# Convolution Toeplitz blocks by transposes of expanded filter rows, in four chunks, and ten reset sweeps

### What is the reference?

```python
# 1. depthwise convolution, 51 x 51, padding 25, of the group-normed x (a group is one channel)
weight = weight_comp[:, IDX_MAP].reshape(C, 1, 51, 51) + kpe   # 13 x 13 values per channel, spread over
x = x + conv(group_norm(x), weight)                            # the offsets by coarse distance groups
# 2. attention over 256 tokens of width 32, with a mask from spikes
t = tokens(x); u = layernorm(t)
cur = u @ Ws + bs
for s in range(256):                     # per sample
    mem = exp(-0.1) * mem + cur[s]
    spike = mem >= 1
    mem = 0 if spike else mem
mask[i, j] = (j in window of i, or j % 16 == 0, or j < 4) and any sample spiked at j
t = t + softmax(mask(q k^T * scale)) v @ Wo + bo
# 3. 33 steps, of which one operation, picked by token 0, runs attention and/or a small FFN, or nothing
t = t + steps(layernorm(t))
```

### What was edited?

The host lays the filter out as `wx[(x', c8), chunk, group, x]` and `kx[(x', c8), k, x]`, both loaded whole. `filter_rows` adds them to rows `filt` of the full filter for 8 channels (a chunk), VectorE for chunks 0 and 1, GpSimd for 2 and 3. A Toeplitz block is then a transpose of 8 neighbouring rows; four transposes fill a PSUM bank, ScalarE and VectorE copy banks in turn. Convolution and token matmuls of a chunk stand between the Toeplitz blocks of the others. 20 matmuls without use stand at the start. The decay factors of the first sweep come from the currents, and a block of sweeps has 10 instead of 12.

```diff
-LIF_ITERS = 12
+LIF_ITERS = 10
+        TBANK = (4, 0, 7)
+        CBANK = (1, 2, 1, 2)
+        WARM = 20
+        TOEP = "AD" * (NE // 2)
+        def filter_rows(ck, eng, tensor_tensor, done):
+            eng.wait_ge(s_wx, 16)
+            eng.wait_ge(s_kx, 16)
+            a = 0
+            for i in range(NQ):
+                n = sum(group_of(k - HW + 1) == i for k in range(NB))
+                tensor_tensor(filt[:, ck, a:a + n, :], kx[:, a:a + n, :],
+                              wx[:, ck, i:i + 1, :].broadcast_to([P, n, HW]), ALU.add).then_inc(done, 1)
+                a += n
...
-            sp.dma_start(w81[:, :], d["w81"]).then_inc(s_w81, 16)
-            sp.dma_start(constb[:, :], d["constb"]).then_inc(s_cb, 16)
+            sp.dma_start(flat(wx[:, :, :, :]), d["wx"]).then_inc(s_wx, 16)
...
-                sp.dma_start(toepk[y * HW:(y + 1) * HW, :, :], shifted).then_inc(s_kpe, 16)
...
+            for ck in (2, 3):
+                filter_rows(ck, pool, nc.gpsimd.tensor_tensor, s_filtP)
...
-            for e in range(NE):
...
-                for i in range(3):
-                    mm = pe.matmul(st.bank(e)[:, :], rowsel[:, a0 * HW:(a0 + YH) * HW],
-                                   flat(gtab[:, 1 if e < YH else 0, i, :, :]), start=(i == 0), stop=(i == 2))
+            pe.wait_ge(s_zero, 1)
+            for i in range(WARM):
+                pe.matmul(bank[0][:, 0:2 * P], ones256[:, 0:P // 2].bitcast(BF16), ones256[:, :].bitcast(BF16), start=True, stop=True)
+            def toeplitz(ck):
+                for i in range(NT):
+                    n = ck * NT + i
+                    done = NQ * (ck % 2) + 1 + group_of(4 * i + 3 + YH - 1 - 15)
+                    pe.wait_ge(s_filtD if ck < 2 else s_filtP, done)
+                    if n >= TRING:
+                        pe.wait_ge(s_toepA if TOEP[n - TRING] == "A" else s_toepD, count(TOEP[n - TRING], TOEP[:n - TRING + 1]))
+                    for u in range(4):
+                        a0 = 4 * i + 3 - u
+                        mm = pe.transpose(bank[TBANK[n % TRING]][:, u * P:(u + 1) * P], flat(filt[:, ck, a0:a0 + YH, :]), ident)
+                    mm.then_inc(s_toep, 1)
...
+            toeplitz(0)
+            # mean of the input (bank 3), as before
+            toeplitz(1)
+            # residual x of half 1 (L583), as before
+            pe.wait_ge(s_xc, NH)
+            convolve(0)
+            toeplitz(2)
+            # variance sums
+            convolve(1)
+            # their pairing
+            toeplitz(3)
+            to_tokens(0)
+            convolve(2)
+            to_tokens(1)
+            convolve(3)
+            to_tokens(2)
+            to_tokens(3)
...
+            # ScalarE
+            act.dma_start(flat(kx[:, :, :]), d["kx"]).then_inc(s_kx, 16)
+            act.dma_start(ident, d["identf"]).then_inc(s_id, 16)
+            copy_toep(0)
+            copy_toep(1)
+            # squares of the centred input
+            copy_toep(2)
+            # vhalf, square root, wait for rstd
+            scale_conv(0)
+            copy_toep(3)
+            scale_conv(2)
...
+            # VectorE
+            for ck in (0, 1):
+                filter_rows(ck, dve, nc.vector.tensor_tensor, s_filtD)
+            copy_toep(0)
+            # centring of the input
+            copy_toep(1)
+            copy_toep(2)
+            # rstd
+            scale_conv(1)
+            copy_toep(3)
+            # block weights and step table, as before
+            scale_conv(3)
...
+            link(nc.vector.tensor_scalar(dec[0][:, 1:S + 1], cur[:, :], 1.0, DECAY, ALU.is_lt, ALU.mult))
             sweeps()
```

More of the change, by code:

```diff
@@ L28 @@
 NP13 = 13
+C8 = 8
+NCK = C // C8
+NB = 2 * HW - 1
 NOPS, NSTEPS, HID = 19, 33, 128
@@ L47, in group_of @@
     return 4 + (q if o >= 0 else -q)
-def bf16_bits(a):
-    return (np.asarray(a) * 0x3F80).astype(np.uint16)
 def constants():
@@ L74, in constants @@
     rank = np.tile(NOPS - np.arange(NOPS, dtype=np.float32), (P, 1))
-    c = {"constf": np.concatenate([ident, blk.reshape(P, -1), col.reshape(P, -1), same.astype(np.float32),
+    c = {"constf": np.concatenate([blk.reshape(P, -1), col.reshape(P, -1), same.astype(np.float32),
                                    pick.reshape(P, -1), stepcode, rank], axis=1)}
@@ L82, in constants @@
     c["maskc"] = np.ascontiguousarray(m).reshape(P, NH * S)
[L84 to L97, removed]
+    c["identf"] = ident
     return c
@@ L107, in sem @@
             return ctx.enter_context(nc.semaphore(name))
-        NB = 2 * HW - 1
-        constf = sb("constf", [P, P + NG * C + NG * B + P + GB * B + NSTEPS + NOPS])
-        constb = sb("constb", [P, P + 2 * NB * 8 + NB * HW], U16)
+        constf = sb("constf", [P, NG * C + NG * B + P + GB * B + NSTEPS + NOPS])
+        ident = sb("ident", [P, P])[:, :]
         at = [0]
@@ L118, in part @@
             return a
-        ident = part(constf, P)
         blk = part(constf, NG * C)
@@ L125, in build @@
         rank = part(constf, NOPS)[0:1, :]
[L126 to L129, removed]
         ones256 = sb("ones256", [P, P])
@@ L138, in build @@
         sqc = sb("sqc", [P, C, NH, B])
[L139 to L142, removed]
+        wx = sb("wx", [P, NCK, NQ, HW])
+        filt = sb("filt", [P, NCK, NB, HW])
         big = sb("big", [P, C * NE * HW])
         toep = big[:, :].rearrange("p (c e x) -> p c e x", c=C, e=NE)
-        toepk = sb("toepk", [P, NE, HW])
+        kx = sb("kx", [P, NB, HW])
         convr = sb("convr", [P, CG, S])
@@ L226, in build @@
         tabd = nc.dram_tensor("step_table", [NOPS, NSTEPS + 1], I32)
-        bank = [ctx.enter_context(nc.psum_tensor(f"bank{i}", [P, 512], F32)) for i in range(8)]
-        s_xrev, s_xin, s_cb, s_cf, s_mask, s_w81, s_kpe, s_wl1, s_wl2, s_tabl = (sem(n) for n in (
-            "reversed_x_loaded", "x_loaded", "constb_loaded", "constf_loaded", "mask_loaded", "w81_loaded", "kpe_loaded",
+        psum = ctx.enter_context(nc.psum_tensor("bank", [P, 8 * 512], F32))
+        bank = [psum[:, i * 512:(i + 1) * 512] for i in range(8)]
+        s_xrev, s_xin, s_id, s_cf, s_mask, s_wx, s_kx, s_wl1, s_wl2, s_tabl = (sem(n) for n in (
+            "reversed_x_loaded", "x_loaded", "identity_loaded", "constf_loaded", "mask_loaded", "filter_weights_loaded", "kpe_loaded",
             "attn_weights_loaded", "attn_value_weights_loaded", "step_masks_loaded"))
@@ L235, in build @@
         s_dve = sem("dve_chain")
-        s_zero, s_w81p = sem("pool_constants_written"), sem("w81_parts_ready")
-        s_gb, s_ga = sem("table_b_in_psum"), sem("table_a_in_psum")
-        s_gcopy = [sem("table_a_banks_copied"), sem("table_b_banks_copied")]
+        s_zero = sem("pool_constants_written")
+        s_filtD, s_filtP = sem("filter_rows_by_dve"), sem("filter_rows_by_pool")
+        s_toep, s_toepA, s_toepD = sem("toeplitz_in_psum"), sem("toeplitz_copied_by_act"), sem("toeplitz_copied_by_dve")
         s_mean, s_xc, s_sq, s_vh, s_vhs, s_vp, s_std, s_rstd = (sem(n) for n in (
@@ L268, in build @@
         AHEAD = len(SCORES)
-        TOEP = "D" * NE
+        TBANK = (4, 0, 7)
+        TRING = len(TBANK)
+        CBANK = (1, 2, 1, 2)
+        NT = NE // 4
+        WARM = 20
+        TOEP = "AD" * (NE // 2)
         CONVT = "DA"
@@ L277, in build @@
         FF = "ADAD" + "ADAD" + "ADAD"
-        K_CONVT = len(TOEP)
+        K_CONVT = 0
         K_WVO = K_CONVT + len(CONVT)
@@ L287, in build @@
         K_H0 = K_YTOK + len(YTOK)
-        STATIC = TOEP + CONVT + PRE + ATTY + YTOK + H0
-        assert K_H0 + len(H0) == len(STATIC) and K_ATT == len(TOEP + CONVT + PRE)
+        STATIC = CONVT + PRE + ATTY + YTOK + H0
+        assert K_H0 + len(H0) == len(STATIC) and K_ATT == len(CONVT + PRE)
         LATT = LPRE + ATTY
@@ L339, in flat, with toep_block @@
             return ap.rearrange(f"p {' '.join(names)} -> p ({' '.join(names)})")
+        def filter_rows(ck, eng, tensor_tensor, done):
[7 more added lines that the diff above has]
+                a += n
+        def toep_block(n):
+            ck, i = divmod(n, NT)
+            src = bank[TBANK[n % TRING]].rearrange("p (e x c) -> p c e x", e=4, x=HW)
+            return toep[:, ck * C8:(ck + 1) * C8, NE - 4 - 4 * i:NE - 4 * i, :], src
         def next_step(eng, step, reg_r, reg_op, reg_code):
@@ L357, in _ @@
             sp.dma_start(constf[:, :], d["constf"]).then_inc(s_cf, 16)
-            kf = d["kpef"]
-            for y in range(YH):
-                shifted = bass.AP(tensor=kf.tensor, offset=(R - YH - y) * KS + R - (HW - 1), ap=[[1, HW], [KS, NE], [1, HW]])
-                sp.dma_start(toepk[y * HW:(y + 1) * HW, :, :], shifted).then_inc(s_kpe, 16)
             sp.dma_start(wl1[:, :], d["wl1"]).then_inc(s_wl1, 16)
@@ L531, in keep_clock @@
                     for i in range(SPARE):
[L532 to L554, removed]
@@ L555, in _ @@
-            mm.then_inc(s_ga, 1)
-            for e in range(NE):
[L558 to L575, removed]
-                for i in range(3):
```

(136 more changed lines are left out.)

### Where does the old version spend its time?

The page is one execution under the profiler, slowest core; times in us unless marked ns, Lnnn a source line. Parts: engine busy times, 40 slices in busy tenths (PEclk is TensorE's granted clock), DMA queues, the critical chain, the costliest instruction groups (busy, mean ns, idle before and its releaser), DMA issues.

```text
span 220.7 us, 4050 instructions
## 1 busy us (share of the span) xinstructions
PE 173.7 (79%) x1186; PEld 113.1 (51%) x1187; DVE 155.9 (71%) x398; ACT 109.1 (49%) x310; POOL 53.4 (24%) x118
## 2 busy tenths in 40 slices
PE   0959999997586499998557579999875999998730
PEld 0525535853275386674432258776432687774210
DVE  5699693493996878895573558978745589787552
ACT  2781201144963546662557356765533567655230
POOL 7000000000024335653000003654510026545100
PEclk9999999999658769999965969999998599999995
DMA  6820000000000000000000000000000000000002
GB/s 192 121 79 3 0 0 4 1 0 0 1 3 0 1 0 0 0 3 0 1 18 6 17 4 0 0 0 0 0 0 14 0 0 0 0 0 0 0 0 97
DMA packets 5637, 3.13 MB, mean 14 GB/s; under 512 B 4083, under 2 KB 4723, under 8 KB 5620
## 3 DMA queue, kind: packets, MB, share of 16 engines
q1 hardware_dynamic: 5620, 2.92, 5.4%
HBM read 2.39 MB, written 0.53 MB: 13 GB/s over the span
## 4 chain that ended last, share of the span: by engine, by line
PE 58%; DVE 18%; issue 8%; ACT 7%; POOL 3%; DVEq 2%; DMA 2%; ACTq 1%; SPq 1%; POOLq 0%
PE bank L505 15%; PE bank L478 8%; PE bank L469 4%; PE bank L577 4%; PE bank L492 4%; PE bank L732 4%; ACT qz L889 3%; PE bank L596 3%; PE bank L620 3%; DVE big L1177 3%; POOL prob L424 3%; DVE big L1026 2%; PE bank L532 2%; DVE minus L1161 2%; PE bank L606 2%
## 5 line engine op out<-in xcount | busy, mean ns | idle before, releaser
L424 POOL TENSOR_SCALAR prob<-prob,einv 128x256 f32<-128x256 f32 x96 | 44.6, 478 | 62.4 <-DVE einv L1172 62.4
L1177 DVE COPY big<-bank 128x512 f32<-128x512 f32 x48 | 32.9, 686 | 6.2 <-PE bank L478 6.1
L478 PE MATMUL bank<-constf,prob 128*128 128x128 f32 x192 | 31.1, 286 | 7.0 <-POOL prob L424 6.9
L811 ACT ACTIVATE prob<-bank,nmax 128x256 f32<-128x256 f32 x64 | 29.7, 471 | 12.8 <-DVE nmax L1164 12.8
L505 PE MATMUL bank<-hT,qz 128*128 128x256 f32 x128 | 33.7, 392 | 0.0
L478 PEld LDWEIGHTS bank<-constf,prob 128*128 128x128 f32 x192 | 22.3, 144 | 19.5 <-POOL prob L424 15.2
L505 PEld LDWEIGHTS bank<-hT,qz 128*128 128x128 f32 x128 | 23.4, 199 | 4.1 <-issue 1.6
L1164 DVE TENSOR_REDUCE nmax<-bank 128x2 f32<-128x512 f32 x32 | 21.8, 687 | 5.1 <-PE bank L505 4.6
L811 ACT ACTIVATE prob<-minus,nmax 128x256 f32<-128x256 f32 x32 | 15.9, 499 | 11.1 <-DVE nmax L1161 8.5
L505 PE MATMUL bank<-kt,qz 128*128 128x256 f32 x64 | 18.5, 421 | 3.2 <-ACT prob L811 3.2
L577 PE MATMUL bank<-gtab,constb 128*128 128x512 bf16 x72 | 16.2, 379 | 1.3 <-DVE big L1026 1.3
(11 more groups left out here) (164 smaller groups left out, 260.7 us busy)
## 6 DMA issues: line engine op xcount, KB each, us to landing
xrev<-xrev_dram SPq DMA_DIRECT2D x1, 512.0 KB, 3.9
xin<-xtok_dram SPq DMA_DIRECT2D x1, 512.0 KB, 4.3
out_dram<-outT SPq DMA_DIRECT2D x2, 256.0 KB, 2.3
constf<-constf_dram SPq DMA_DIRECT2D x1, 282.0 KB, 4.5
constb<-constb_dram SPq DMA_DIRECT2D x1, 280.0 KB, 2.8
maskc<-maskc_dram SPq DMA_DIRECT2D x1, 256.0 KB, 4.1
toepk<-kpef_dram SPq DMA_DIRECT2D x8, 24.0 KB, 3.4
wa<-wa_dram SPq DMA_DIRECT2D x3, 56.0 KB, 1.8
```

The lines of the kernel that those rows point to most:

```text
L424: last = nc.gpsimd.tensor_scalar(prob[b % NPB][:, ih, :], prob[b % NPB][:, ih, :], einv[:, b, ih:ih + 1], 1.0, ALU.mult, ALU.mult)
L478: mm = pe.transpose(bank[2 + b % 2][:, jh * S + ih * P:jh * S + (ih + 1) * P], prob[b % NPB][:, ih, jh * P:(jh + 1) * P], ident)
L811: e = nc.scalar.activation(prob[b % NPB][:, ih, :], scores, ACT.Exp, bias=nmax[:, b, ih:ih + 1], scale=-1.0 if masked else 1.0, accum_out= ...
L1177: nc.vector.tensor_copy(flat(probT[b % NTB]), bank[2 + b % 2][:, :]).then_inc(s_PT, 1)
```

### How fast was the old version?

| what | value |
|---|---|
| time, median of 3 (lowest to highest) | 223.11 us (222.28 to 223.25) |
| the profiled execution: its time, its span | 222.52 us, 220.7 us |
| TensorE busy / VectorE / ScalarE / GpSimd | 79% / 71% / 49% / 24% |
| 72 bf16 Toeplitz matmuls (L577), busy | 16.2 us |
| 24 VectorE additions of kpe (L1026), busy | 15.5 us, 695 ns each |
| gtab copies on ScalarE (L823), mean of one | 2359 ns |
| first Toeplitz matmul (L577) begins | 12.25 us |
| residual x of half 1 (L583), TensorE | 1.97 us |
| variance sums (L566) and their pairing (L573), TensorE | 1.84 and 0.28 us |
| load of constb, 280 KB, and of xrev, 512 KB: issue to landing | 2.8 and 3.9 us |
| one sweep on VectorE (scan 0.68 us, factors 0.28 us), start to start | 1.03 us |
| sweeps run; test after them, to the spikes | 12; 2.7 us |

### Faster or slower?

Run time went down by 1.5%.

The changed kernel takes 218.57 us (median of 4 runs, 217.88 to 220.15), the kernel before on the same chip 222.69 us (222.05 to 223.25). The ratio is 0.9847, 95% interval 0.9803 to 0.9891: 1.5% faster, some 3.4 us. The profiled execution took 218.97 us with a span of 217.2 us, 3.5 us less than before.

A forecast was written before the change was run, and what follows sets the result against it. TensorE bounds the start: first transpose 5.5 us, then transposes 15.8, mean 1.7, residual 2.0, variances 2.0, convolution 7.0, tokens 3.7, stalls 1.8, ending at 39.5; first half at 39.0, 3.4 us earlier. Forecast 219.6 us, range 217.4 to 222.2.

The forecast's parts named there:

- TensorE bounds the stretch and the shift is passed on: Up to the first layernorm at 42.4 us: TensorE sets the time, and an earlier start reaches the end nearly whole.
- The first Toeplitz matmuls wait until 12.2 us for the slow copies of the table: Kernel before: the first Toeplitz matmuls wait until 12.2 us on table split, table matmuls and bf16 copies, which the change removes.
- Four transposes take 0.66 us, 24 groups 15.8 us: Toeplitz blocks on TensorE: 96 fp32 transposes cost 15.8 us, as much as the 72 bf16 matmuls (16.2 us).
- Stalls of about 1.8 us, mostly in the last chunk; copies should hide: TensorE waits about 1.8 us, mostly for last-chunk copies behind square root and scaling; copies shared by ScalarE and VectorE hide.
- First transpose at 5.5 us: TensorE's start: first transpose at about 5.5 us, once filter, identity and two additions are there; load lands 2.8 us after issue.
- Mean 1.7, residual 2.0, variances 2.0, convolution 7.0 us: TensorE's other work before the first layernorm, at these times; the mean falls from 3.18 us as warm-up matmuls raise the clock.
- The dropped sweeps save almost nothing: At the spikes: two sweeps fewer, about 1.8 us net, hardly help, as TensorE scores until 69.86 us and counts only then.
- Strongest way to the other side: resets not settled after ten sweeps: Sweeps on VectorE: ten more run with their test, some 12 us, time about 230 us; slower in all had chance 0.10.

### Why was the prediction right, and which of its terms were not?

The forecast was 219.6 us, with TensorE's path to the first token half shortened by 3.4 us, to 39.0 us, and everything behind it unchanged. Measured were 218.57 us and 38.99 us, and the stretch from there to the end kept its length (178.3 before, 178.2 us after). The main cause of the 1.5% is therefore this: the path to the first layernorm, most of it TensorE's work, is 3.41 us shorter. Two things do it. One is a TensorE at full rate when its first work arrives: in the changed kernel the first transposes took 0.13 us each with the 20 start matmuls and 0.22 us without them, and in the kernel before the mean of the input took 1.95 us with them and 3.18 us without. The kernel before with only these matmuls added ran at 0.9924 of its time, and the changed kernel without them at 0.9908 instead of 0.9847. The other is the new way to the Toeplitz blocks, which begin at 6.42 instead of 12.25 us and cost TensorE 12.2 us in transposes instead of 16.2 us in bf16 matmuls plus the tables: it is in the 0.9908 that is left without the start matmuls, to which the ten sweeps add at most 0.40 us and the order of the chunks nothing. By the times, each is about half of the gain, with intervals (0.9882 to 0.9967 and 0.9864 to 0.9952) too wide to say it closer. By the start of the layernorm the start matmuls alone give less: 0.94 us added to the kernel before; and of the 2.33 us that the changed kernel lost without them, 1.59 us came from a later stretch at half clock that need not be theirs. Which part of the gain of the blocks is the earlier beginning, which the cheaper work on TensorE, and which the 15.5 us of additions taken off VectorE, no run separates. The third part, chunks between convolutions, gave some back: with all blocks first the kernel took 216.69 us, ratio 0.9732.

Point by point:

- *TensorE bounds the stretch and the shift is passed on.* The shift was passed on whole. TensorE bounds the stretch only in the main: in the kernel before, the end of the Toeplitz blocks hung on VectorE's additions for 4.5 us. In the changed kernel a fifth transpose in each group of four, 2.2 us of TensorE work, moved the first token half by 1.06 us, or by 1.34 us without the 0.28 us by which its first transpose began earlier; so six tenths of added work come through, and TensorE's waits take the rest.
- *The first Toeplitz matmuls wait until 12.2 us for the slow copies of the table.* Misread. The copies that they need had ended by 11.41 us; the last table matmul, just ahead of them on TensorE, waited for VectorE to have centred the input:

```profile
12.20 0.22 PE L540 MATMUL bank<-w81p,constb 81*128 81x96 bf16 x1 [1.45 <-DVE xcc L1017]
```

- *Four transposes take 0.66 us, 24 groups 15.8 us.* This term failed: 96 transposes were busy for 12.2 us, 0.13 us each (16 in 2.06 us). The price came from four transposes that stand alone. In the changed kernel, too, four alone take 0.65 us (L610), but eight take 1.06, 16 take 2.06 and 24 take 3.03 us: some 0.12 us for each and 0.15 us once per row (an estimate from these four). The kernel before had a row of eight that gives 0.13 us each:

```profile
49.11 1.04 PE L614 MATMUL bank<-constf,xh 128*128 128x128 f32 x8
```

- *Stalls of about 1.8 us, mostly in the last chunk; copies should hide.* Failed by 2.4 us in the other direction. The waits were 2.03 us in the last chunk, behind table load, square root and scaling, as forecast, but also 1.25 and 0.90 us in the first two. There VectorE's copy stood behind its own filter additions (3.98 us for 18) and behind the centring of the input (1.97 us). A ring of three banks does not hide a copy if its engine serves something else first. The additions were slow because GpSimd's ran beside them: with GpSimd held back they took 2.36 us. The Trainium skill says of this, in "SBUF — State Buffer", section "SBUF: two separate sides", that a VectorE operation with two SBUF inputs and a GpSimd operation that reads SBUF take turns on a shared port pair, the loser being blocked; these additions have two SBUF inputs, and the trace agrees.
- *First transpose at 5.5 us.* It came at 6.42 us, when the identity matrix landed, 5.2 us after its issue at 1.21 us; the forecast had worked from the 2.8 us of another load. VectorE's additions were not what it waited for: when they ran at full speed, the first transpose still came at 6.17 us, behind the same load.
- *Mean 1.7, residual 2.0, variances 2.0, convolution 7.0 us.* The chain shows 1.73, 1.72, 2.0 and 7.4 us (four times 1.86). The mean's price was right, its reason only in part: without the start matmuls it took 1.88 us all the same, as 24 transposes ran ahead of it.
- *The dropped sweeps save almost nothing.* Right. With 12 sweeps put back the spikes came at 65.77 instead of 63.39 us, and TensorE waited 0.40 us for them, which is the most that the two sweeps can have cost.
- *Strongest way to the other side: resets not settled after ten sweeps.* It did not happen; one block ran.

The transposes were 3.6 us shorter than forecast, the stalls 2.4 us and the start 0.9 us longer, and these errors nearly cancelled. The total was right by the mechanism, its exactness was luck.

### What carries over to other kernels?

When a path is bound by one engine, price its new work from rows in which the same operation runs in a long chain, and look for stalls in the order of the *other* engines: for each buffer of the ring, what does the engine that empties it do first? Before you interleave stages, ask which engine-wide step (here a table load and a square root) lands between a producer and its copies; running the producers through and hiding that step beside the next stage gained a further 1.2% here. A few useless matmuls while the first loads are under way were worth 0.8% by themselves, and removing two sweeps from an engine that waits later anyway was worth at most 0.4 us.

### What did the runs show of the hardware?

TensorE's rate at the start is not in the granted clock. In the kernel before, the mean took 3.18 us with a granted clock of 1.00 in every window of 1 us up to 57 us; with 20 matmuls ahead of it the same took 1.95 us. For the first work behind an idle start, read the durations.

Transposes alone bring the full rate: without the start matmuls TensorE did nothing but 24 transposes, for 5.27 us (0.22 us each), and the mean behind them took 1.88 us, as in the changed kernel. The Trainium skill, "TensorE: Matmul & The Clock Gate", section "Part 4: PE-mode transpose", says that transposes do not count as busy for the clock in the same way and that the full clock does not engage for them; here 96 fp32 transposes ran at 0.13 us each, so the measurement decides against it for this form.

An idle time of about 2 us on TensorE was followed by 1.2 GHz in three profiled executions (no start matmuls: 0.50 from 32 to 35 us; GpSimd's rows later: 0.50 from 31 to 33 us; the kernel before with start matmuls: 0.50 from 12 to 14 us) and by nothing in two (the changed kernel, and the one with 12 sweeps, both 1.00). The order without that idle time kept 1.00 until 51 us. With five transposes for four the clock fell to 0.50 from 49 to 52 us behind an idle time of only 0.98 us. The same idle time thus cost 2 us in one execution and 3.6 us in another; what decides it, and whether another execution of the same program would show the same, is not settled by one profile of each.
